# Two attention layers on eight cores: named PSUM banks for rings, a new order of steps, a transposed residual

## The chip, the cores and the metric
One Trainium2 chip, 8 cores. Each core computes one batch element alone, with the same program; nothing passes between cores. The metric is the device time of the slowest core in microseconds (us).

## The reference, cut to what matters
All float32. For one batch element: `x` is 112 x 256, the context `y` 375 x 256. The first layer is a decoder block with 16 heads of 16 channels:

```
n1  = layernorm(x; ln1);  q, k, v = split(n1 @ sa_wqkv)
P   = softmax(mask(q k^T / 16))            # 112 x 112 per head, causal and padding
r   = x + (P v) @ sa_wproj + sa_bproj
q2  = layernorm(r; ln2) @ ed_wq;  k2, v2 = split(layernorm(y; ln2) @ ed_wkv)
r   = r + (softmax(q2 k2^T / 16) v2) @ ed_wproj + ed_bproj     # 112 x 375 per head
r   = r + relu(layernorm(x; ln3) @ ff_w1 + ff_b1) @ ff_w2 + ff_b2
```

The second layer is attention with one head of 256 channels from `r` to `y`, no scale: queries `r Wq^T + bq`, keys `y Wk^T + bk`, values `y Wv^T + bv`, scores set to -1e9 where an integer mask is 0, softmax over 375, and `r` is added.

## The kernel before, in words
Everything stays in SBUF; the weights are loaded once, 16 loads in a fixed order on SP's queue (L268), two small ones on ScalarE's. The context is handled in three blocks of 125 rows. No loop is tiled further: the work is some 164 named steps, and the list `STEPS`, written out in the code, gives one order for them. Every engine walks the same list and does its own part of each step, in that order; semaphores hold an engine until what it needs is there. So a step's place sets what it is queued behind on each engine.

TensorE's steps: `warm` (bf16 matmuls of zeros), `x_T` (transpose of the normalized x), `sa_pre` (the causal mask put into a score tile), `qkv` and `qka` (q and k of the two halves of the channels), `sa_s` (all self-attention scores), `sa_PT` (transpose of the probabilities of four heads, four transposes), `sa_pv` (values), `sa_R` (the reciprocal sums spread over channels), `sa_proj`, `ln2_T`, `q2a`/`q2v`, `xs_T`, `k2`, `v2`, `x_s g i` (the scores of one of 16 heads against the context), `x_PT g i` (its probabilities transposed, three transposes), `x_pv`, `x_R`, `ffn_up` (8), `ffn_dn` (2), `x_half` and `x_proj`, and for the second layer `k1`, `v1`, `q1`, `l1_fill`, `l1_s`, `l1_r2`, `l1_pT`, `l1_out`. A head's scores use 32 rows of the array, and the four heads of a `g` use four different sets of rows (L753).

VectorE takes row minima (`sa_min`, `x_min`; the scores are kept negated), subtracts (`sa_sub`), sums (`sa_sum`), does the statistics and the reciprocals, and moves tiles from PSUM to SBUF. ScalarE does the exponentials (`sa_exp`, `x_exp`, `l1_exp`), `y_hat`, and moves the other tiles. Which of the two evicts a tile is fixed for some steps and given by the set `BY_DVE` for the kinds in `EITHER`. GpSimd makes constants and three reciprocal roots.

PSUM has eight banks, one tile each: a ring of four for scores (`ringS`), one bank for tiles that ScalarE evicts (`ringA`), a ring of two for those that VectorE evicts (`ringV`), and one (`pvb`) for warm-ups and values. A tile of a ring may be written when the tile one turn of the ring before has been evicted (`to_act`, `to_dve`, `to_scores`). The residual of the first attention, `res`, goes into the output's accumulation as a matmul with the identity (L788), and `x_r2` adds the sum of two biases.

Of the kernel before, what the change touches and what calls it, by code (L numbers as in the profile page):

```python
# [7 lines left out]
F32 = mybir.dt.float32  # L8
# [29 lines left out]

SR, AR, VR = 4, 1, 2
# [29 lines left out]
EITHER = ("k1", "v1", "v2", "ffn_up", "k2", "xs_T", "sa_PT", "sa_R", "x_PT", "x_R", "q1", "l1_pT")  # L69
# [7 lines left out]
L1_TILE = R2_TILE + 1  # L77


def numbered(tiles, dve):  # L80
# [6 lines left out]
    return first  # L87


def build_program(nc):  # L90
# [22 lines left out]

    a_first = numbered(TO_ACT, False)
    v_first = numbered(TO_DVE, True)

    with ExitStack() as ctx:
# [77 lines left out]
        bsum = sb("bsum", [P, CC])  # L195
        r2T = sb("r2T", [P, CC, T])
# [59 lines left out]
        def scores(n):  # L256
            return ringS[:, n % SR, :]
# [8 lines left out]
        def _(sp):  # L266
# [21 lines left out]
            load_weight("wq1", wq1, wq1_d)  # L288
# [36 lines left out]
        def _(act):  # L325
# [7 lines left out]
            def tile(s):  # L333
                act.wait_ge(a_filled, a_first[s] + 1)
                return ringA[:, a_first[s] % AR, :]
# [5 lines left out]
            for s in STEPS:  # L341
# [36 lines left out]
                if kind == "x_exp":  # L378
                    n = G * g + int(args[1])
                    c, l = quad(g)  # L380
                    act.wait_ge(xmin_set, n + 1)
                    act.activation(xp[:, n, :], scores(X_TILE + n)[0:T, 0:J], ACT.Exp, bias=xmin[:, n:n + 1], scale=-1.0,  # L382
                                   accum_out=per_head(total["x"])[:, c, int(args[1]), l:l + 1]).then_inc(s_emptied, 1)
# [31 lines left out]
        def _(dve):  # L415
            def tile(s):
                dve.wait_ge(v_filled, v_first[s] + 1)
                return ringV[:, v_first[s] % VR, :]
# [30 lines left out]
            for s in STEPS:  # L449
# [163 lines left out]
        def _(pe):  # L613
# [40 lines left out]
            def turn(s, src):  # L654
                tr(to_act(s)[:, 0:T], src[:, 0:P], identf[0:T, 0:T]).then_inc(a_filled, 1)
# [272 lines left out]
```

## Time and profile before
| | us |
|---|---|
| median of 3 runs | 64.22 (64.05 to 65.3) |
| the profiled execution | 64.04 |
| its span, slowest core | 62.2 (all cores 61.3 to 62.2) |
| TensorE busy | 55.6 (89%) |
| VectorE busy | 40.8 (66%) |
| ScalarE busy | 25.1 (40%) |
| loads move | until about 23 us |

The profile is of one execution, on its slowest core. "PE" is TensorE's matmul side and "PEld" its weight loads, DVE VectorE, ACT ScalarE, POOL GpSimd. An fp32 matmul leaves two records, a transpose one. The end of a matmul record is modelled and includes its way through the pipe, so records overlap; the chain shows their pitch. A ring's name in a row is the tile pool written or read.

### The profile page before, as it was taken

What the parts mean: (1) busy time and instruction counts of PE and PEld (TensorE: products, weight loads), DVE (VectorE), ACT (ScalarE), POOL (GpSimd) and SP (SyncE); (2) the same over time, 40 slices, a digit from 0 to 9 for tenths busy, and PEclk for the clock granted to TensorE, in tenths of its full rate; (3) what the DMA queues carried; (4) which work ended last, traced back from release to release, by engine and by line L of the source; (5) the groups of instructions that cost most, each with busy time, mean ns of one, the idle gap of its engine ahead of it and who ended that gap; (6) DMA issues with size and microseconds to landing.
All of it is one profiled execution on the core that took longest, in us unless ns stands there. A gap on an engine that the chain in (4) does not pass through costs nothing.

```text
span 62.2 us, 1309 instructions; the slowest of 8 cores (61.3 to 62.2 us)
## 1 busy us (share of the span) xinstructions
PE 55.6 (89%) x466; PEld 40.5 (65%) x466; DVE 40.8 (66%) x111; ACT 25.1 (40%) x73; POOL 3.5 (6%) x15
## 2 busy tenths in 40 slices
PE   2999799987889699999999999998999999998920
PEld 0334495967588475395666496766899979776900
DVE  2992339699999897543799997979634412455230
ACT  0800404098755201322395987919720010118100
POOL 5402000500000000300000000000000000000000
PEclk9999999999999999999999999999999999999998
DMA  0798989999999950000000000000000000000002
GB/s 0 199 214 263 286 282 287 325 318 248 343 379 303 369 220 20 0 0 0 0 0 11 5 0 0 0 0 11 0 0 0 0 0 0 0 11 0 0 5 69
DMA packets 2664, 6.48 MB, mean 104 GB/s; under 512 B 434, under 2 KB 882, under 8 KB 2402
## 3 DMA queue, kind: packets, MB, share of 16 engines
q1 hardware_dynamic: 2512, 6.39, 34.1%
q8 instruction: 4, 0.07, 0.4%
q10 hardware_dynamic: 146, 0.01, 0.2%
q14 instruction: 2, 0.02, 0.1%
HBM read 6.28 MB, written 0.11 MB: 103 GB/s over the span
## 4 chain that ended last, share of the span: by engine, by line
PE 76%; DVE 17%; issue 2%; DVEq 1%
PE ringV L651 12%; PE pvb L670 9%; PE ringS L753 7%; PE ringV L759 6%; PE ringS L787 6%; PE ringA L826 4%; PE ringV L826 4%; PE ringA L651 4%; DVE smin L512 4%; PE ringA L759 4%; DVE total_sa L521 3%; DVE sd L516 3%; PE ringS L772 2%; PE pvb L772 2%; PE ringS L855 2%
## 5 line engine op out<-in xcount | busy, mean ns | idle before, releaser
L382 ACT ACTIVATE xp<-ringS,xmin 112x375 f32<-112x375 f32 x16 | 9.1, 574 | 4.8 <-DVE xmin L539 4.7
L539 DVE TENSOR_REDUCE xmin<-ringS 112x1 f32<-112x375 f32 x16 | 8.0, 541 | 1.9 <-PE ringS L753 1.8
L591 DVE COPY xpT<-ringV 125x336 f32<-125x336 f32 x11 | 5.3, 501 | 2.2 <-PE ringV L759 2.2
L670 PE MATMUL pvb<-warm 128*128 128x512 bf16 x14 | 5.5, 559 | 1.2 <-DVE warm L448 1.2
L759 PE MATMUL ringV<-identf,xp 112*125 112x112 f32 x33 | 5.1, 277 | 0.0
L759 PEld LDWEIGHTS ringV<-identf,xp 112*125 112x125 f32 x33 | 4.4, 190 | 1.1 <-DVE xpT L591 0.8
L753 PE MATMUL ringS<-k2T,q2m 32*112 32x375 f32 x32 | 4.5, 518 | 0.0
L670 PEld LDWEIGHTS pvb<-warm 128*128 128x128 bf16 x14 | 1.7, 131 | 3.6 <-issue 2.2
L787 PE MATMUL ringS<-hT,w_sb 128*128 128x112 f32 x32 | 3.9, 275 | 0.0
L787 PEld LDWEIGHTS ringS<-hT,w_sb 128*128 128x128 f32 x32 | 3.7, 192 | 0.0
L651 PE MATMUL ringV<-x3T,w_sb 128*128 128x112 f32 x20 | 3.1, 279 | 0.3 <-DVE k2T L582 0.3
L382 ACT ACTIVATION_READ_ACCUMULATOR xp<-ringS,xmin 112x1 f32 x16 | 3.2, 199 | 0.0
L313 POOL TENSOR_TENSOR rstd<-veps,half 112x1 f32<-112x1 f32 (+1 forms) x3 | 2.0, 655 | 21.1 <-DVE veps L429 21.1
L759 PEld LDWEIGHTS ringA<-identf,xp 112*125 112x125 f32 x15 | 2.0, 187 | 1.6 <-ACT xpT L385 1.1
L651 PEld LDWEIGHTS ringV<-x3T,w_sb 128*128 128x128 f32 x20 | 2.6, 191 | 0.5 <-DVE k2T L582 0.5
L651 PE MATMUL ringV<-yT_sb,wkT_sb 128*128 128x375 f32 x8 | 2.9, 482 | 0.0
L512 DVE TENSOR_REDUCE smin<-ringS 112x4 f32<-112x452 f32 x4 | 2.5, 624 | 0.5 <-PE ringS L700 0.5
L759 PE MATMUL ringA<-identf,xp 112*125 112x112 f32 x15 | 2.7, 291 | 0.0
L516 DVE TENSOR_TENSOR sd<-smin,ringS 112x448 f32<-112x448 f32 x4 | 2.4, 610 | 0.0
L385 ACT COPY xpT<-ringA 125x336 f32<-125x336 f32 x5 | 2.2, 437 | 0.5 <-PE ringA L759 0.4
L521 DVE TENSOR_REDUCE total_sa<-sp 112x4 f32<-112x448 f32 x4 | 2.3, 608 | 0.0
L409 ACT ACTIVATE l1p<-ringS,l1min 112x125 f32<-112x125 f32 x3 | 1.1, 361 | 2.6 <-DVE l1min L566 2.6
(160 smaller groups left out, 104.8 us busy)
## 6 DMA issues: line engine op xcount, KB each, us to landing
w_sb<-w SPq DMA_DIRECT2D x2, 1024.0 KB, 11.4
wqk_sb<-wqk SPq DMA_DIRECT2D x1, 512.0 KB, 5.4
wproj_sb<-wproj SPq DMA_DIRECT2D x2, 256.0 KB, 9.8
wq_sb<-wq SPq DMA_DIRECT2D x2, 256.0 KB, 12.0
wkv_sb<-wkv SPq DMA_DIRECT2D x1, 512.0 KB, 12.2
y_in<-y SPq DMA_DIRECT2D x1, 384.0 KB, 5.8
yT_sb<-yT SPq DMA_DIRECT2D x1, 375.0 KB, 10.7
wv_sb<-wv SPq DMA_DIRECT2D x1, 256.0 KB, 9.7
```

What stands on the lines that cost most here:

```text
L382: act.activation(xp[:, n, :], scores(X_TILE + n)[0:T, 0:J], ACT.Exp, bias=xmin[:, n:n + 1], scale=-1.0, accum_out=per_head(total["x"])[:, ...
L512: dve.tensor_reduce(smin[:, g, :], scores(g)[0:T, 0:G * TW].rearrange("t (i s) -> t i s", i=G), AX.X, ALU.min).then_inc(smin_set, 1)
L516: dve.tensor_tensor(sd[:, g, :, :], smin[:, g, :].unsqueeze(2).to_broadcast([T, G, T]), scores(g)[0:T, 0:G * TW].rearrange("t (i s) -> t i ...
L521: dve.tensor_reduce(per_head(total["sa"])[:, :, g, :], sp_[:, g, :].rearrange("t (c l s) -> t c l s", c=CC, l=2), AX.X, ALU.add)\
L539: dve.tensor_reduce(xmin[:, n:n + 1], scores(X_TILE + n)[0:T, 0:J], AX.X, ALU.min).then_inc(xmin_set, 1)
L591: dve.tensor_copy(xpT[:, G * g + int(args[1]), :], tile(s)[0:JC, 0:NJ * T]).then_inc(v_emptied, 1)
L651: last = mm(t, wt[:, c, c0:c0 + P], rhs[:, c, :], start=(c == 0), stop=(c == CC - 1))
L670: mm(pvb[:, :], warm[:, 0:P], warm[:, :], start=True, stop=True)
L753: mm(t[0:T, 0:J], q2m[rows, c, l, :], k2T[rows, c, :], start=True, stop=True).then_inc(s_filled, 1)
L759: last = tr(t[0:JC, T * j:T * j + T], xp[:, n, JC * j:JC * j + JC], identf[0:T, 0:T])
L787: mm(t[:, T * g:T * g + T], w2[:, f, P * g:P * g + P], hT[:, f, :], start=(g == f == 0), stop=False)
L826: last = mm(t[0:JC, 0:C], src[:, c, JC * g:JC * g + JC], wt[:, c, c0:c0 + C], start=(c == 0), stop=(c == CC - 1))
```

## The change
Eight banks are one pool. Each of the 90 tiles has its bank by a written list (`BANK`), and a tile waits only for the eviction of the tile that had the bank last. The order of the steps, the set `BY_DVE` and the order of the loads are new. The residual is transposed (`res_T`, two transposes, one evicted by each engine, the biases added there) and added in `x_r2`, in place of the two matmuls with the identity. The buffers `vz` and `v2z` are cleared only in the 32 of 64 columns that the values don't fill, and the constants' step is split (`zero_v2`, `zero_v`, `sums`, `parity`, `identb`).

```diff
-SR, AR, VR = 4, 1, 2
+BANKS = 8
 STEPS = [s.strip() for s in """
-    consts, warm 10, x_stats, sa_pre 0, hide, sa_pre 1, sa_pre 2, x_hat, x_T, sa_pre 3, qkv, qka, y_stats, warm 4,
-    sa_s 0 1 2 3, sa_min 0, ffn_up 5, y_bias, y_hat, sa_min 1, sa_sub 0, sa_min 2, ffn_up 0, sa_sub 1, ffn_up 7,
-    sa_min 3, sa_sub 2, ffn_up 4, sa_exp 0, sa_sub 3, v, sa_exp 1, ffn_up 3, sa_exp 2, sa_sum 0, sa_exp 3, sa_PT 0,
-    sa_PT 1, sa_PT 3, sa_sum 1, sa_PT 2, sa_sum 2, sa_sum 3, sa_rs, ffn_up 2, xs_T 1, xs_T 0, sa_mul, sa_pv 0,
-    sa_pv 1, sa_R, xb, k1 0, sa_proj, ln2_stats, k2 0, ln2_hat, k2 1, ln2_T, ffn_up 1, q2a, q2v, x_min 0 0,
-    x_min 0 1, v2 1, x_s 0 0, x_exp 0 0, x_min 0 2, x_s 0 1, x_s 0 2, x_exp 0 1, x_exp 0 2, x_s 0 3, x_min 0 3,
-    v2 0, k1 1, x_PT 0 0, x_exp 0 3, x_s 1 0, x_s 1 1, x_min 1 0, x_s 1 2, x_min 1 1, x_exp 1 0, x_exp 1 1,
-    x_PT 0 1, x_min 1 2, v2 2, x_s 1 3, x_min 1 3, x_exp 1 2, x_s 2 0, x_min 2 0, x_PT 0 2, x_PT 1 0, ffn_up 6,
-    x_rs 0, x_exp 1 3, x_PT 0 3, x_exp 2 0, x_exp 2 1, x_s 2 1, x_min 2 1, x_s 2 2, x_exp 2 2, x_s 2 3, x_exp 2 3,
-    x_PT 1 1, x_min 2 2, x_min 2 3, x_PT 1 3, x_exp 3 0, x_PT 1 2, x_pv 0, x_PT 2 0, x_s 3 0, x_s 3 1, x_s 3 2,
-    x_min 3 0, x_s 3 3, x_PT 2 3, x_min 3 1, x_exp 3 1, x_PT 2 1, x_PT 2 2, x_min 3 2, x_min 3 3, x_exp 3 2, x_pv 1,
-    x_pv 2, x_exp 3 3, x_R 0, x_PT 3 1, x_PT 3 0, ffn_dn 0, masks, x_PT 3 2, x_PT 3 3, ffn_dn 1, x_mul 0, x_R 1,
-    x_rs 1, x_mul 1, x_pv 3, x_r2, x_half, x_proj, v1 0, q1 0, q1 1, l1_fill, l1_exp 0, l1_min, l1_s, l1_exp 1,
-    l1_r2, l1_exp 2, v1 1, v1 2, l1_pT 1, l1_pT 0, l1_rs, l1_pT 2, l1_out""".split(",")]
-BY_DVE = {"ffn_up 0", "ffn_up 1", "ffn_up 2", "ffn_up 4", "ffn_up 6", "k1 0", "k1 1", "k2 1", "l1_pT 0", "l1_pT 1",
-          "q1 0", "q1 1", "sa_PT 0", "sa_PT 3", "v1 1", "v2 1", "v2 2", "x_PT 0 0", "x_PT 0 1", "x_PT 1 0", "x_PT 1 2",
-          "x_PT 1 3", "x_PT 2 0", "x_PT 2 1", "x_PT 2 2", "x_PT 3 1", "x_PT 3 2", "x_PT 3 3", "x_R 0", "xs_T 1"}
+    zero_v2, zero_v, x_stats, hide, warm 10, x_hat, x_T, sa_pre 0, sums, parity, sa_pre 1, sa_pre 2, qkv, qka,
+    warm 4, sa_pre 3, sa_s 0 1 2 3, y_stats, y_hat, sa_min 0, sa_exp 0, y_bias, sa_min 1, k1 0, k1 1, sa_min 2,
+    sa_sub 0, sa_exp 1, sa_exp 2, sa_sub 1, sa_min 3, sa_sub 2, sa_sub 3, sa_sum 0, sa_sum 1, sa_sum 2, sa_sum 3,
+    sa_rs, v, v1 0, sa_exp 3, xs_T 0, sa_PT 1, sa_PT 0, sa_PT 2, sa_PT 3, ffn_up 2, ffn_up 0, sa_mul, xs_T 1, sa_R,
+    sa_pv 0, sa_pv 1, xb, ffn_up 4, sa_proj, ln2_stats, k2 1, k2 0, ln2_hat, ln2_T, res_T 1, res_T 0, ffn_up 6, q2v,
+    identb, q2a, ffn_up 3, x_exp 0 0, ffn_up 7, x_s 0 0, x_exp 0 1, x_s 0 1, x_s 0 2, x_min 0 0, x_min 0 1, x_s 0 3,
+    ffn_up 1, x_min 0 2, x_exp 0 2, x_min 0 3, v2 0, x_min 1 0, x_min 1 1, x_s 1 0, x_s 1 1, x_exp 0 3, x_exp 1 0,
+    x_s 1 2, x_exp 1 1, x_s 1 3, v2 1, x_exp 1 2, x_min 1 2, x_min 1 3, x_exp 1 3, v2 2, x_exp 2 0, x_s 2 0,
+    x_s 2 1, x_min 2 0, x_s 2 2, x_exp 2 1, x_min 2 1, x_exp 2 2, x_s 2 3, ffn_up 5, x_min 2 2, x_PT 0 3, x_PT 0 0,
+    x_min 2 3, x_PT 0 2, x_exp 2 3, x_PT 1 3, x_PT 2 0, x_PT 1 0, x_PT 0 1, x_PT 2 1, x_PT 1 1, x_PT 1 2, x_PT 2 2,
+    x_PT 2 3, x_s 3 0, x_exp 3 0, x_s 3 1, x_min 3 0, x_s 3 2, x_s 3 3, x_pv 0, x_pv 1, x_min 3 1, x_pv 2,
+    x_exp 3 1, x_PT 3 0, x_rs 0, x_exp 3 2, x_min 3 2, x_min 3 3, x_R 0, x_PT 3 1, x_exp 3 3, ffn_dn 0, x_rs 1,
+    masks, x_PT 3 2, x_mul 0, x_PT 3 3, x_R 1, x_mul 1, ffn_dn 1, x_pv 3, x_r2, l1_exp 0, x_half, x_proj, l1_fill,
+    q1 0, l1_exp 1, q1 1, l1_s, l1_min, v1 1, l1_exp 2, v1 2, l1_pT 0, l1_pT 1, l1_rs, l1_r2, l1_pT 2, l1_out""".split(",")]
+BY_DVE = {"ffn_up 0", "ffn_up 1", "ffn_up 3", "ffn_up 4", "ffn_up 5", "ffn_up 7", "q1 0", "q1 1", "res_T 0", "v1 0",
+          "v1 1", "v1 2", "v2 0", "v2 1", "v2 2", "x_PT 0 2", "x_PT 0 3", "x_PT 1 0", "x_PT 1 1", "x_PT 1 3",
+          "x_PT 2 3", "x_PT 3 1", "x_R 1", "xs_T 0"}
+BANK = """
+    0 1 2 3 4 5 6 7 0 1 2 6 7 0 3 4 2 6 5 1 4 2 6 5 1 7 0 2 3 6 4 5 1 7 0 2 6 3 5 4 1 7 0 2 6 7 3 5 0 4 1 5 2 6 0 7
+    3 6 4 1 0 5 7 3 6 2 1 4 0 7 5 3 2 6 1 4 2 1 0 6 7 2 5 0 1 3 4 7 2 5""".split()
...
+    tiles = [(s, k) for s in STEPS for k in range(len(tiles_of(s)))]
+    bank = {t: int(b) for t, b in zip(tiles, BANK)}
...
             load("x", x_in[:, :], x)
             load_weight("wqk", wqk, wqk_d)
             load_weight("y", y_in, y)
-            load_weight("w1", w1, w1_d)
-            load_weight("wproj2", wproj2, wproj2_d)
-            load_weight("wv", wv, wv_d)
-            load_weight("wq2", wq2, wq2_d)
-            load_weight("wproj", wproj, wproj_d)
-            load_weight("rows", brow, rows)
-            load("mask", mk_in[:, :], mask)
             load_weight("wkT", wkT, wkT_d)
             load_weight("yT", yT, yT_d)
+            load_weight("wv", wv, wv_d)
             load_weight("wvT", wvT, wvT_d)
+            load_weight("w1", w1, w1_d)
+            load_weight("rows", brow, rows)
+            load_weight("wq2", wq2, wq2_d)
             load_weight("wkv2", wkv2, wkv2_d)
+            load_weight("wproj", wproj, wproj_d)
+            load_weight("wproj2", wproj2, wproj2_d)
+            load("mask", mk_in[:, :], mask)
+            load_weight("wq1", wq1, wq1_d)
             load_weight("w2", w2, w2_d)
-            load_weight("wq1", wq1, wq1_d)
...
-                if s == "consts":
-                    dve.memset(v2z[:, :, :, :], 0.0).then_inc(consts["v2z"], 1)
-                    dve.memset(vz[:, :, :], 0.0).then_inc(consts["vz"], 1)
+                if s == "zero_v":
+                    dve.memset(vz[:, :, D:D + W], 0.0).then_inc(consts["vz"], 1)
+                if s == "zero_v2":
+                    dve.memset(v2z[:, :, :, D:D + W], 0.0).then_inc(consts["v2z"], 1)
...
                 if kind == "x_r2":
                     dve.wait_ge(s_filled, R2_TILE + 1)
-                    dve.wait_ge(bsum_set, 1)
-                    dve.tensor_tensor(r2T[:, :, :], scores(R2_TILE)[:, 0:CC * T].rearrange("p (c t) -> p c t", c=CC),
-                                      bsum[:, :].unsqueeze(2).to_broadcast([P, CC, T]), ALU.add).then_inc(s_emptied, 1)
+                    for c in range(CC):
+                        dve.wait_ge(*emptied(f"res_T {c}"))
+                    dve.tensor_tensor(r2T[:, :, :].rearrange("p c t -> p (c t)"), counted_tile(R2_TILE)[:, 0:CC * T],
+                                      resT[:, :, :].rearrange("p c t -> p (c t)"), ALU.add).then_inc(s_emptied, 1)
...
+                if s in BY_DVE and kind == "res_T":
+                    t = tile(s)
+                    dve.wait_ge(bsum_set, 1)
+                    dve.tensor_scalar(resT[:, g, :], t[:, 0:T], bsum[:, g:g + 1], None, ALU.add).then_inc(v_emptied, 1)
...
-            def to_dve(s, k=0):
-                n = v_first[s] + k
-                if n >= VR:
-                    pe.wait_ge(v_emptied, n - VR + 1)
-                return ringV[:, n % VR, :]
...
+            def begin(s, k=0):
+
+                n = tiles.index((s, k))
+                b = bank[s, k]
+                for o, i in [t for t in tiles[:n] if bank[t] == b][-1:]:
+                    whose = tiles_of(o)[i]
+                    if whose == "act":
+                        pe.wait_ge(a_emptied, a_first[o] + 1)
+                    if whose == "dve":
+                        pe.wait_ge(v_emptied, v_first[o] + 1)
+                    if whose == "counted":
+                        pe.wait_ge(s_emptied, COUNTED[o] + 1)
+                    if whose == "values":
+                        pe.wait_ge(aT_set[VALUES[o]], 1)
+                return psum[:, b, :]
...
-                    after_dve("sa_proj")
                     for f in range(FC):
                         mm(t[:, T * g:T * g + T], w2[:, f, P * g:P * g + P], hT[:, f, :], start=(g == f == 0), stop=False)
-                    mm(t[:, T * g:T * g + T], res[:, P * g:P * g + P], identf[0:T, 0:T], start=False, stop=False)
+                if kind == "res_T":
+                    t = begin(s)
+                    after_dve("sa_proj")
+                    tr(t[:, 0:T], res[:, P * g:P * g + P], identf[0:T, 0:T]).then_inc(filled(s), 1)
```

## Rows read from the trace of the kernel before

**Rows 1.** The page: busy time of each engine; 40 slices, clock and loads.
```profile
PE 55.6 (89%) x466; PEld 40.5 (65%) x466; DVE 40.8 (66%) x111; ACT 25.1 (40%) x73; POOL 3.5 (6%) x15
...
PEclk9999999999999999999999999999999999999998
...
GB/s 0 199 214 263 286 282 287 325 318 248 343 379 303 369 220 20 0 0 0 0 0 11 5 0 0 0 0 11 0 0 0 0 0 0 0 11 0 0 5 69
```

**Rows 2.** Waits of TensorE: who waited for whom, us in total, times, longest.
```profile
PE ringA L660 <- DVE rs_wide_sa L442: 0.5, 1, 0.5
...
PE ringV L708 <- DVE hT L605: 0.2, 1, 0.2
```

**Rows 3.** The chain of waits in order: start us, us on the chain, what.
```profile
1.19 4.45 PE pvb L670 x10
5.64 1.13 PE ringS L691 x3
...
7.71 1.15 PE ringV L651 x8
8.85 0.89 PE ringA L651 x8
9.74 0.86 PE pvb L670 x4
10.61 1.06 PE ringS L700 x32
...
23.44 1.26 PE ringA L651 x4
...
28.20 0.88 PE ringV L826 x4
29.08 0.84 PE ringS L753 x8
29.92 1.06 PE ringA L826 x4
...
34.77 0.82 PE ringS L753 x4
...
38.58 0.66 PE ringV L759 x6
39.23 0.71 PE pvb L772 x24
...
45.17 1.79 PE ringS L787 x16
46.96 0.22 PE ringS L788 x2
...
50.66 1.23 PE ringS L798 x8
...
57.97 1.29 PE ringV L874 x10
```

**Rows 4.** Timeline of VectorE, the start: start us, us, what.
```profile
1.40 1.34 DVE L457 MEMSET v2z<- 125x1536 f32 x1 [0.27 <-issue]
...
5.16 0.41 DVE L435 TENSOR_SCALAR xhat<-x_in,mv,rstd 112x256 f32<-112x256 f32 x1 [0.45 <-POOL rstd L313]
```

**Rows 5.** DMA issues: tensor, queue, count, KB, us from issue to landing.
```profile
yT_sb<-yT SPq DMA_DIRECT2D x1, 375.0 KB, 10.7
```

**Rows 6.** Timeline of VectorE and ScalarE, later stretches.
```profile
12.55 1.57 ACT L365 ACTIVATE yhat<-y_in,ybias,rstd 125x256 f32<-125x256 f32 x3
...
18.47 1.66 DVE L521 TENSOR_REDUCE total_sa<-sp 112x4 f32<-112x448 f32 x3
...
25.43 0.41 DVE L435 TENSOR_SCALAR rhat<-res,mv,rstd 112x256 f32<-112x256 f32 x1 [0.66 <-POOL rstd L313]
...
31.18 0.99 DVE L539 TENSOR_REDUCE xmin<-ringS 112x1 f32<-112x375 f32 x2
```

**Rows 7.** A stretch: length, busy us (instructions) by engine, TensorE clock, DMA.
```profile
29.00:41.40 12.40, 12.37 (x101) 7.97 (x100) 10.26 (x24) 8.70 (x28) 0.00 (x0) 1.00 0.01 2
```

More of the change, by code:

```diff
@@ L70 @@
+BY_DVE = {"ffn_up 0", "ffn_up 1", "ffn_up 3", "ffn_up 4", "ffn_up 5", "ffn_up 7", "q1 0", "q1 1", "res_T 0", "v1 0",
+          "v1 1", "v1 2", "v2 0", "v2 1", "v2 2", "x_PT 0 2", "x_PT 0 3", "x_PT 1 0", "x_PT 1 1", "x_PT 1 3",
+          "x_PT 2 3", "x_PT 3 1", "x_R 1", "xs_T 0"}
+EITHER = ("k1", "v1", "v2", "ffn_up", "k2", "xs_T", "sa_PT", "sa_R", "x_PT", "x_R", "res_T", "q1", "l1_pT")
 TO_ACT = {n: 1 for n in ("x_T", "qka", "ln2_T", "q2a")}
@@ L77 @@
 L1_TILE = R2_TILE + 1
+COUNTED = {f"sa_pre {n}": n for n in range(NG)} | {f"x_s {n // G} {n % G}": X_TILE + n for n in range(H)} | {
+    "x_pv 2": PV_TILE, "ffn_dn 0": R2_TILE, "l1_fill": L1_TILE}
+VALUES = {"sa_pv 0": "sa", "x_pv 0": "x"}
+BANK = """
+    0 1 2 3 4 5 6 7 0 1 2 6 7 0 3 4 2 6 5 1 4 2 6 5 1 7 0 2 3 6 4 5 1 7 0 2 6 3 5 4 1 7 0 2 6 7 3 5 0 4 1 5 2 6 0 7
+    3 6 4 1 0 5 7 3 6 2 1 4 0 7 5 3 2 6 1 4 2 1 0 6 7 2 5 0 1 3 4 7 2 5""".split()
 def numbered(tiles, dve):
@@ L87, in numbered, with tiles_of @@
     return first
+def tiles_of(s):
+    kind = s.split()[0]
+    if kind in EITHER:
+        return ["dve" if s in BY_DVE else "act"]
+    if kind == "warm":
+        return ["pe"]
+    if s in COUNTED:
+        return ["counted"]
+    if s in VALUES:
+        return ["values"]
+    return ["act"] * TO_ACT.get(kind, 0) + ["dve"] * TO_DVE.get(kind, 0)
 def build_program(nc):
@@ L254, in quad, with counted_tile, values_tile @@
             return g // 2, g % 2
-        def scores(n):
-            return ringS[:, n % SR, :]
+        def counted_tile(n):
+            return psum[:, bank[next(s for s in COUNTED if COUNTED[s] == n), 0], :]
+        def values_tile(a):
+            return psum[:, bank[next(s for s in VALUES if VALUES[s] == a), 0], :]
         def per_head(a):
@@ L334, in tile @@
                 act.wait_ge(a_filled, a_first[s] + 1)
-                return ringA[:, a_first[s] % AR, :]
+                return psum[:, bank[s, 0], :]
             def affine(dst, t, g, b):
@@ L381, in _ @@
                     act.wait_ge(xmin_set, n + 1)
-                    act.activation(xp[:, n, :], scores(X_TILE + n)[0:T, 0:J], ACT.Exp, bias=xmin[:, n:n + 1], scale=-1.0,
+                    act.activation(xp[:, n, :], counted_tile(X_TILE + n)[0:T, 0:J], ACT.Exp, bias=xmin[:, n:n + 1], scale=-1.0,
                                    accum_out=per_head(total["x"])[:, c, int(args[1]), l:l + 1]).then_inc(s_emptied, 1)
@@ L417, in tile @@
                 dve.wait_ge(v_filled, v_first[s] + 1)
-                return ringV[:, v_first[s] % VR, :]
+                return psum[:, bank[s, len(tiles_of(s)) - 1], :]
             def layer_stats(n, src, p, lo):
@@ L488, in _ @@
                     dve.tensor_tensor(xb[:, :], x_in[:, :], brow[:, 0, :], ALU.add).then_inc(xb_set, 1)
+                if s == "sums":
+                    dve.wait_ge(loaded["cols"], 16)
                     dve.tensor_tensor(bsum[:, :], chan[:, BED, :], chan[:, BF2, :], ALU.add).then_inc(bsum_set, 1)
@@ L538, in _ @@
                     dve.wait_ge(s_filled, X_TILE + n + 1)
-                    dve.tensor_reduce(xmin[:, n:n + 1], scores(X_TILE + n)[0:T, 0:J], AX.X, ALU.min).then_inc(xmin_set, 1)
+                    dve.tensor_reduce(xmin[:, n:n + 1], counted_tile(X_TILE + n)[0:T, 0:J], AX.X, ALU.min).then_inc(xmin_set, 1)
                 if kind == "x_rs":
@@ L565, in _ @@
                     dve.wait_ge(s_filled, L1_TILE + 1)
-                    dve.tensor_reduce(l1min[:, :], scores(L1_TILE)[0:T, 0:J], AX.X, ALU.min).then_inc(l1min_set, 1)
+                    dve.tensor_reduce(l1min[:, :], counted_tile(L1_TILE)[0:T, 0:J], AX.X, ALU.min).then_inc(l1min_set, 1)
                 if kind == "l1_rs":
@@ L577, in _ @@
                         lo, hi = P * n, P * n + P
-                        dve.scalar_tensor_tensor(out=result[:, lo:hi], in0=ringV[0:T, (v_first[s] + n) % VR, 0:P],
+                        dve.scalar_tensor_tensor(out=result[:, lo:hi], in0=psum[0:T, bank[s, n], 0:P],
                                                  scalar=l1rs[:, :], in1=r2b[:, lo:hi], op0=ALU.mult, op1=ALU.add)\
@@ L667, in _ @@
                 if kind == "warm":
+                    t = begin(s)
                     for _ in range(g):
-                        mm(pvb[:, :], warm[:, 0:P], warm[:, :], start=True, stop=True)
+                        mm(t, warm[:, 0:P], warm[:, :], start=True, stop=True)
                 if kind == "x_T":
@@ L677, in _ @@
                     pe.wait_ge(loaded["wqk"], 16)
-                    t = to_act(s) if kind == "qka" else to_dve(s)
+                    t = begin(s)
                     for w in range(2):
@@ L699, in _ @@
                         for n in (int(v) for v in args):
-                            last = mm(scores(n)[0:T, TW * i:TW * i + T], qm[32 * n:32 * n + 32, c, l, :],
+                            last = mm(counted_tile(n)[0:T, TW * i:TW * i + T], qm[32 * n:32 * n + 32, c, l, :],
                                       kT[32 * n:32 * n + 32, c, :], start=False, stop=(i == G - 1))
@@ L797, in _ @@
                     for o in range(CC):
-                        last = mm(scores(R2_TILE)[:, T * o:T * o + T], wproj2[:, c, P * o:P * o + P], aT["x"][:, c, :],
+                        last = mm(counted_tile(R2_TILE)[:, T * o:T * o + T], wproj2[:, c, P * o:P * o + P], aT["x"][:, c, :],
                                   start=False, stop=(c == o == CC - 1))
@@ L854, in _ @@
                         after(f"q1 {c}")
-                        last = mm(scores(L1_TILE)[0:T, 0:J], q1T[:, c, :], k1T[:, c, :], start=False, stop=(c == CC - 1))
+                        last = mm(counted_tile(L1_TILE)[0:T, 0:J], q1T[:, c, :], k1T[:, c, :], start=False, stop=(c == CC - 1))
                     last.then_inc(s_filled, 1)
                 if kind == "l1_r2":
-                    t = to_dve(s)
+                    t = begin(s)
                     pe.wait_ge(s_emptied, R2_TILE + 1)
@@ L867, in _ @@
                 if kind == "l1_out":
-                    halves = [to_dve(s, n) for n in range(CC)]
+                    halves = [begin(s, n) for n in range(CC)]
                     for j in range(NJ):
```

83 lines of the change are left out of this document (39 added, 44 removed).

## The prediction
> **What bounds the kernel now.** I read the page first, then the waits, the chain, and the timeline of single stretches. On the page TensorE is busy 89% of 62.2 us, VectorE 66%, ScalarE 40% [rows 1]. TensorE starts at 1.19 and its last instruction ends at 59.25; what follows (two results, the store) is not touched. The chain runs 76% over TensorE [rows 3]. So the question is how far TensorE's 58.06 us lie above its bare work. The waits of TensorE are nine rows: one for the first memset, then eight of 0.5 to 0.2 us that sum to 2.6 (the first and the last of the eight stand in [rows 2]). Each costs more than its gap, for the next weights aren't loaded and the pipe is empty: the chain gives eight matmul records 1.15 us behind a wait, 0.89 without one [rows 3]. A last loss is in the cross-attention scores: two `x_s` in a row take 0.82 us and four take 0.84, for their four row groups overlap; what follows pays some 0.18 more (the `v2` projection takes 1.06 behind scores, 0.88 otherwise) [rows 3]. So a group of scores costs 1.0 whether it holds two or four.
>
> **Bare work.** I price every TensorE step with chain rows of stretches that don't wait [rows 3]: 14 warm-ups 5.3 (4.45 and 0.86); `x_T` 0.38; 4 `sa_pre` at 0.38; `qkv`, `qka` 1.78; `sa_s` 1.06; 2 `k1`, 2 `k2` at 1.26; 8 `ffn_up` at 0.445; `v`, 3 `v1`, 3 `v2` and `sa_proj` at 0.88; 83 transposes at 0.11 (16 `x_PT` of three, 4 `sa_PT` of four, 19 others) 9.1; 4 `x_pv` 2.84; `sa_pv`, 32 records of that kind, 0.97; 2 `ffn_dn` 3.58; `x_half` and `x_proj` 1.23; 2 `q1`, 2 `q2` like `ffn_up` 1.8; `l1_s` like a `k1` 1.26, with the bf16 `l1_fill` ahead 1.4; `l1_out` 1.29. With four groups of scores (4.08) the changed order adds up to about 52.0. The old one has five groups (`x_s 1 3` was joined to `x_s 2 0`, `x_s 2 1` came later), +1.02, and adds the residual by a matmul with the identity, 0.22 for each half where a transpose takes 0.11, +0.22 [rows 3]: 53.3. So before loses 58.06 - 53.3 = 4.8 us in waits. The change removes 1.2 us of work for sure. The rest of the forecast is what its waits come to.
>
> **The new order, stage by stage.** *Start.* VectorE clears 768 + 256 elements a partition where it cleared 1536 + 512, 1.34 us for the larger [rows 4]. At the same rate that is half of it less; if 32-element runs cost as much as the whole, nothing. It doesn't matter: `xhat` ended at 5.57 [rows 4], the warm-ups at 5.64 [rows 3]. What counts is that `x_T` now comes ahead of three `sa_pre`: they fill the 0.35 us in which TensorE waited for x1T. `qkv` starts at 5.64 + 0.38 + 1.13 = 7.15 for 7.71. `sums` and `parity` (4 small VectorE steps, 0.8 us) sit between x3T, done near 7.0, and `qkv`'s eviction at 8.1: covered; without cover they'd move `sa_s` by what they exceed. `sa_pre 3` goes behind the warm-ups, so `sa_s` ends at 11.3 for 11.67.
>
> *Loads.* `k1` now runs at 11.3, so wkT and yT move to fourth and fifth place of SP's queue. yT landed 10.7 us after its issue at 7.4 [rows 5], at 18.1, when the slices of the page add up to 4.7 MB; its place in the queue was at 4.2 MB. So a load lands some 0.5 MB behind its place. Its new place is 1.7 MB; 2.2 MB have moved at 10.2 us: 1.1 us of margin. w1 lands by this near 15.3 (used at 18), wkv2 18.2 (used 21.8), wproj 18.9 (used 21), w2 last near 23 as before. No cost.
>
> *Self-attention, 11.3 to `sa_proj`.* TensorE: `k1`, `k1`, `v`, `v1 0`, `xs_T 0` to 15.9, then `sa_PT 1`, which needs the second exp. ScalarE: `y_hat` from 12.05 for 1.57, exp 0, both `k1` (0.6 each; it evicted none before), exp 1 at 16.0 (`y_hat` by its row, an exp taken like a sum, 0.55 [rows 6]). Gap 0.1. It then evicts all four `sa_PT` (0.5 each) to 19.0, `ffn_up 2`, `xs_T 1`, `sa_R` to 20.3: ScalarE is full here. VectorE: 4 minima, 4 subtractions, 4 sums at 0.55 [rows 6], reciprocals to 18.4, `v` 18.8, `v1 0`, `xs_T 0` 19.8, `ffn_up 0`. TensorE reaches `sa_pv` at 19.4 (last `sa_PT` 19.0, `v` 18.8: margins 0.4 and 0.6), and `sa_proj` waits for the product to 21.0, gap 0.2. Before it started there at 22.42, with 0.8 us less work of later stages done.
>
> *To the scores.* `k2 1`, `k2 0` end at 24.3; `rhat`, which ended at 25.84 [rows 6], 2.36 us behind the start of `sa_proj`'s eviction, ends at 24.4: gap 0.1. The k2T copy on ScalarE is ahead of xqT: `q2v` waits 0.1. The two residual transposes' evictions (0.35 each, one on each engine) are hidden here by `ffn_up 6`. `x_s 0 0` at 27.3 for 29.08.
>
> *Scores and transposes.* VectorE is the tightest: minima at a pitch of 0.46 to 0.5 [rows 6], copies 0.44: 12 minima, 6 `x_PT`, 3 `v2`, 2 `ffn_up` make 9.9 us from 28.1, so it is level with TensorE's 11.3 from 27.3. ScalarE's exps follow the minima. Walking the named banks: `x_s 2 2` wants the bank of `v2 1`, free at 32.2, wanted at 32.35; `x_PT 1 3` that of `ffn_up 5`, free at 34.75, wanted at 34.8; `x_PT 0 1`, `x_PT 1 1`, `x_s 3 3` come within 0.1 of theirs. I leave 0.3 for the lot. `x_s 3` ends at 38.75 for 41.38.
>
> *Values and projections.* `x_exp 3 2` now stands behind the eviction of `x_PT 3 0` on ScalarE, and that tile is made after three `x_pv`: the exp starts at 42.0, `x_exp 3 3` ends at 43.6. `ffn_dn 0` (1.79 us [rows 3]) holds TensorE to 43.65, so this is hidden; `ffn_dn 1` hides `x_R 1`. `x_proj` ends at 48.15 for 51.88.
>
> *Tail.* `v1 0` no longer stands between `x_proj` and `q1`, and `l1_fill` alone covers `r2T`: a gap of 0.35, and 0.15 ahead of `l1_s`, as q1T has no `l1_fill` beside it. At `l1_out`, whose two banks are those of `q1 1` and `v1 1`, 0.1. The moved `l1_r2` is hidden by these.
>
> **Sum.** Gaps 1.4 us, in eleven waits (one in self-attention and one at `sa_proj`, two before the scores, four at the banks, three in the tail); a missed weight load is another 0.1 each, my estimate of the load alone, from a refill of 0.26 of which some 0.16 is the last matmul's end that the gap leaves out: 1.1. TensorE ends at 1.19 + 52.0 + 2.5 = 55.7 for 59.25: -3.5 us. The profiled execution took 64.04 (its span 62.2 and 1.84 around it), so 60.5; the median of the runs shown is 0.18 above it: 60.7 us.
>
> A bound from both sides for what no row shows: a wait on a named bank may cost nothing beyond the eviction (1.1 less, 59.6 us), or a full 0.26, as behind x1T (1.15 for 0.89), for each of the eleven (1.8 more, 62.5). I take the 0.1 because the bank is usually free early.
>
> **The rule against it.** Before, TensorE's longest run of transposes only is three tiles, nine instructions, 1.0 us at the row's price [rows 3], and the granted clock stays at 1.00, the 2.4 GHz level, over the whole stretch [rows 7]. The new order has thirty-six in a row, 4 us. The Trainium skill (TensorE: Matmul & The Clock Gate, Part 4: PE-mode transpose) says that transposes don't count as work for the clock. By that rule the clock would fall to 1.2 GHz in this run; no row here shows one that long.
>
> **Rivals.**
> (a) *Evictions pace scores and transposes.* VectorE and ScalarE take whole durations (0.54, 0.50, 0.57) rather than pitches: VectorE's 23 steps make 11.4 us, not 9.9, and TensorE waits at each tile. For it: VectorE is at 10.3 busy of 12.4 us here already. Costs 1 to 1.5 us: 62.0. It shows as TensorE waits on minima and copies from 30 to 39. Chance 0.15.
> (b) *Gains are given back within 2%.* The full refills of the bound together with (a): 62.9 to 64. Chance 0.06.
> (c) *Slower: the clock falls* in the run of transposes at 34 to 38 and stays at 1.2 GHz. Each us of packed work done there takes two. The gain of 3.5 is used up after 3.5 us of it, and the time is past +2% (65.5) after 4.8, that is if it holds from 37 over `x_s 3`, three `x_pv` and into `ffn_dn`. It is 67.3 if it holds to the end of `ffn_dn 0`, 6.6 us on. Against it: 1.00 in every stretch, and VectorE-made gaps no longer than 0.5. Chance 0.05; a shorter fall lands in (b).
> (d) *The pool does nothing*: most of the eight waits were for data (x1T, exp, 1/sum), only four for a ring's slot (about 1.2 us). The gain then comes from the order, and the time is that of the forecast; this is about the reason, not the number.
>
> **Numbers.** Forecast 0.74 (59.5 to 61.5), (a) 0.15, (b) 0.06, (c) 0.05. The range that holds eight in ten takes in most of (a): 59.4 to 62.5. A measurement of this kernel tells about 2% (1.3 us) from no change: faster means below 62.9. Forecast, and nearly all of (a): 0.87; within 2%: 0.08; slower: 0.05.
>
> **What would show it.** Right: `x_s` as four groups of eight records; `qkv` near 7.15; `x_s 0 0` near 27.3; `x_proj`'s end near 48; a wait of some 0.3 between `x_proj` and `q1`; the clock at 1.00. Wrong: waits on xpT or xmin that sum to over 1 us; `k1 0` waiting for yT at 11.3; ScalarE late for `sa_pv`; `x_exp 3 3` ending after `ffn_dn 0`; a clock below 1 after 34 us.

## The result

| | before | changed |
|---|---|---|
| median, us | 64.30 (64.05 to 65.3, 4 runs) | 59.92 (59.57 to 60.35, 4 runs) |
| ratio, 95% interval | | 0.933 (0.928 to 0.939) |
| profiled execution | 64.04 | 59.91 |
| span, slowest core | 62.2 | 58.1 |
| TensorE's last end on the chain of waits | 59.25 | 55.17 |

4.4 us faster; 60.7 was forecast, in a range of 59.4 to 62.5. Two further sessions gave ratios of 0.934 and 0.933.

The page of the changed kernel (first line of part 1, clock and loads of part 2; against [rows 1]):

```profile
PE 52.2 (90%) x464; PEld 39.2 (67%) x464; DVE 36.8 (63%) x105; ACT 27.7 (48%) x81; POOL 3.5 (6%) x15
...
PEclk9999999999999999999999999999999999999999
...
GB/s 0 109 104 282 305 286 268 333 335 309 272 320 289 335 286 345 152 11 0 0 0 17 0 0 0 0 0 11 0 0 0 0 0 0 0 11 0 0 19 60
```

TensorE's share hardly moved, 89 to 90%: it was and is the bound. Its busy time fell by 3.4 us, from 55.6 to 52.2; the rest of the 4.1 by which it ends earlier is idle time. The chain of waits of the changed kernel (start us, us on the chain, what), from `sa_proj` on; it answers to [rows 3]:

```profile
7.01 13.85 DMA wproj_sb<-wproj
20.86 0.09 issue
20.95 1.09 PE psum L770 x4
22.04 2.53 PE psum L687 x8
...
24.90 0.19 PE psum L828 x2
25.09 2.58 PE psum L687 x20
27.68 0.83 PE psum L791 x8
28.51 0.63 PE psum L687 x4
...
32.76 0.83 PE psum L791 x8
...
34.22 3.93 PE psum L797 x36
38.15 0.83 PE psum L791 x8
38.98 1.86 PE psum L810 x72
...
46.91 1.24 PE psum L838 x8
48.16 0.02 issue
48.18 0.40 DVE r2T L591
...
48.72 1.12 PE psum L687 x8
...
53.84 1.33 PE psum L914 x10
```

From 20.95 to 48.16 the chain never leaves TensorE. Scores stand in groups of eight records, 0.83 us each, and twelve `x_PT` run as 36 transposes in 3.93 us, 0.109 each. The chain no longer starts at the warm-up, as before, but at a load. The waits of TensorE say why (who waited for whom, us in total, times, longest; against [rows 2]):

```profile
PE psum L707 <- DVE warm L477: 1.2, 1, 1.2
PE psum L687 <- DMA wqk_sb<-wqk: 0.7, 1, 0.7
PE psum L687 <- DVE r2T L591: 0.4, 1, 0.4
PE psum L687 <- issue: 0.4, 1, 0.4
PE psum L770 <- DMA wproj_sb<-wproj: 0.3, 1, 0.3
PE psum L914 <- ACT p1T L441: 0.2, 1, 0.2
```

Behind the warm-up there are five, 1.9 us in all, where there were eight of 2.6. None is for a bank. Three are for loads: wqk, yT ("issue" at 11.39; yT was issued at 2.59 and took 8.7 us, so it landed at 11.3), and wproj. On the four cores of this execution that don't wait for wqk, 1, 3, 5 and 6, TensorE ends 0.8 to 1.4 us earlier than on this one.

The start of TensorE's timeline (start us, us, what; in brackets the idle time before it and what ended it):
```profile
1.19 4.11 PE L707 MATMUL psum<-warm 128*128 128x512 bf16 x10 [1.19 <-DVE warm L477]
...
5.53 0.74 PE L728 MATMUL psum<-hide,spot 128*112 128x452 bf16 x3
6.97 2.01 PE L687 MATMUL psum<-x1T,wqk_sb 128*128 128x112 f32 x16 [0.70 <-DMA wqk_sb<-wqk]
```
The three `sa_pre` take 0.74 us, and their end is at 6.27. In the kernel before, three took 1.13 [rows 3].

### The profile page after: what moved, and what is told of

Its sections match the earlier page's. It is cut to its first block, busy times and chain, and to the rows that moved or that the text cites. A ratio compares the mean times of both kernels' runs of the same rounds, so it can differ in the third digit from the quotient of the medians.

```text
span 58.1 us, 1311 instructions; the slowest of 8 cores (56.7 to 58.1 us)
## 1 busy us (share of the span) xinstructions
PE 52.2 (90%) x464; PEld 39.2 (67%) x464; DVE 36.8 (63%) x105; ACT 27.7 (48%) x81; POOL 3.5 (6%) x15
## 4 chain that ended last, share of the span: by engine, by line
PE 57%; DMA 24%; SPq 10%; issue 2%; DVE 1%; ACT 1%; DVEq 1%
DMA wproj_sb<-wproj 24%; PE psum L687 13%; SPq L293 10%; PE psum L797 9%; PE psum L866 8%; PE psum L824 6%; PE psum L791 6%; PE psum L810 4%; PE psum L895 3%; PE psum L914 2%; PE psum L838 2%; PE psum L770 2%; ACT p1T L441 1%; DVE r2T L591 1%; DVE result L614 1%
## 5 line engine op out<-in xcount | busy, mean ns | idle before, releaser
L407 ACT ACTIVATE xp<-psum,xmin 112x375 f32<-112x375 f32 x16 | 9.1, 573 | 2.9 <-DVE xmin L574 2.7
L574 DVE TENSOR_REDUCE xmin<-psum 112x1 f32<-112x375 f32 x16 | 8.1, 542 | 0.8 <-PE psum L791 0.8
L707 PE MATMUL psum<-warm 128*128 128x512 bf16 x14 | 5.1, 532 | 1.2 <-DVE warm L477 1.2
L797 PE MATMUL psum<-identf,xp 112*125 112x112 f32 x48 | 5.9, 274 | 0.0
L797 PEld LDWEIGHTS psum<-identf,xp 112*125 112x125 f32 x48 | 5.6, 189 | 0.2 <-issue 0.2
L687 PEld LDWEIGHTS psum<-x3T,w_sb 128*128 128x128 f32 x32 | 4.0, 191 | 1.4 <-DVE hT L641 0.5
L687 PE MATMUL psum<-x3T,w_sb 128*128 128x112 f32 x32 | 4.9, 285 | 0.0
L824 PE MATMUL psum<-hT,w_sb 128*128 128x112 f32 x32 | 4.0, 277 | 0.0
L824 PEld LDWEIGHTS psum<-hT,w_sb 128*128 128x128 f32 x32 | 3.7, 192 | 0.1
L791 PE MATMUL psum<-k2T,q2m 32*112 32x375 f32 x32 | 3.6, 519 | 0.0
## 6 DMA issues: line engine op xcount, KB each, us to landing
wkv_sb<-wkv SPq DMA_DIRECT2D x1, 512.0 KB, 13.5
wproj_sb<-wproj SPq DMA_DIRECT2D x2, 256.0 KB, 13.9
```

The costliest lines, as they stand in the source:

```text
L407: act.activation(xp[:, n, :], counted_tile(X_TILE + n)[0:T, 0:J], ACT.Exp, bias=xmin[:, n:n + 1], scale=-1.0, accum_out=per_head(total["x" ...
L574: dve.tensor_reduce(xmin[:, n:n + 1], counted_tile(X_TILE + n)[0:T, 0:J], AX.X, ALU.min).then_inc(xmin_set, 1)
L687: last = mm(t, wt[:, c, c0:c0 + P], rhs[:, c, :], start=(c == 0), stop=(c == CC - 1))
L707: mm(t, warm[:, 0:P], warm[:, :], start=True, stop=True)
L791: mm(t[0:T, 0:J], q2m[rows, c, l, :], k2T[rows, c, :], start=True, stop=True).then_inc(s_filled, 1)
L797: last = tr(t[0:JC, T * j:T * j + T], xp[:, n, JC * j:JC * j + JC], identf[0:T, 0:T])
```

## Experiments
Each is the changed kernel with the edit shown. Ratios are to the kernel before; beside the changed kernel's 0.933 a difference of about 0.006 can be told. Lines are of each run's slowest core.

**The order on rings.** The tiles are put in the old rings; order, loads and evictors stay.
```diff
-BANK = """ 0 1 2 3 4 5 6 7 0 1 2 6 7 ... """
+# counted tiles: number % 4; ScalarE's tiles: 4; VectorE's: 5 and 6 in turn; warm-ups and values: 7
```


> The changed kernel with its order, loads and evictors, but its 90 tiles put in the old rings by number: four banks for scores, one for ScalarE's tiles, two for VectorE's, one for warm-ups and values; the waits follow from that. Theory (the named banks carry the order): ScalarE's four sa_PT and its six x_PT of the long run each wait for the eviction ahead in their one bank, so a tile costs about 0.9 us for 0.45, 2 us in self-attention and 2 in the transposes, and the third group of scores waits for exp 1 3, 1 us: 64 to 66 us. Rival (the pool does nothing, the order alone gains): 60 to 60.5 us.

88.86 us, ratio 1.379 (1.369 to 1.388), far beyond what was expected. Waits of TensorE, the first three:
```profile
PE psum L797 <- ACT xpT L410: 2.0, 5, 0.5
PE psum L687 <- ACT k1T L421: 2.0, 1, 2.0
PE psum L745 <- ACT spT L400: 1.9, 3, 0.6
```
The named tiles wait as expected, `sa_PT` 0.62 us each for the one bank of ScalarE. All waits behind the warm-up add up to 13.9 us against 1.9. But the span grew by 29, and TensorE's busy time from 52.2 to 69.2 for the same matmuls. Stretches of it (length, busy us of PE, PEld, DVE, ACT, POOL, granted clock, DMA share, GB/s):
```profile
22.00:32.00 10.00, 6.75 (x50) 5.07 (x52) 1.00 (x2) 3.50 (x7) 0.00 (x0) 0.67 0.15 61
...
45.00:47.00 2.00, 2.00 (x11) 0.73 (x10) 0.40 (x2) 0.00 (x0) 0.00 (x0) 0.50 0.03 8
```
0.50 is the 1.2 GHz level. Between 15 and 66 us the clock stood at 0.50 in four stretches with 22.2 us of busy TensorE in them; at the upper level these would have taken about half, so by this estimate some 11 of the 17 us are the clock's. Part of the rest is the end of the last matmul ahead of each wait, some 0.16 us each, which the records count as busy. The expectation priced the waits and left out what they do to the clock. The run keeps the new evictors, which give ScalarE's one bank more tiles than the old ones did; the new order on rings with the old evictors was not run.

**The pool with the old order.** Named banks, transposed residual and half clears; order, loads and evictors of before.
```diff
-    (the changed STEPS, BY_DVE, loads)
+    (those of before, res_T 1 and res_T 0 behind ln2_T; consts as zero_v2, zero_v, identb, parity; sums behind xb)
+    each tile in the bank whose last tile is evicted earliest in the list
```


> The pool of named banks, the transposed residual and the half clears with the OLD order of steps, old order of loads and old evictors; a tile takes the bank whose last tile is evicted earliest in the list. Theory (four of the eight waits were for a ring's slot, 1.2 us, and 0.1 of refill each; the residual 0.2): 62.4 to 62.8 us. Rival (the pool does nothing): 64.0. Rival (the pool is all, the order nothing): 60 to 60.5.

64.59 us, ratio 1.003 (1.000 to 1.007). The rival holds, the pool does nothing by itself, and the theory misses by 2 us. Waits of TensorE behind the warm-up, the first four:
```profile
PE psum L690 <- issue: 1.0, 1, 1.0
PE psum L699 <- DVE rs_wide_sa L474: 0.6, 1, 0.6
PE psum L748 <- ACT sp L401: 0.6, 1, 0.6
PE psum L917 <- ACT p1T L444: 0.4, 1, 0.4
```
No wait for a slot is left. They became waits for data: the one for an exp grew from 0.26 to 0.61, that for the reciprocal sums from 0.52 to 0.63. The first one is `ffn_up 5` at 11.6, whose weights, w1, come fourth in the old queue. In the kernel before six of the eight cores have that wait too, 0.6 to 1.2 us; the core whose rows the prediction read, core 2, is not among them. So the old order of loads has a price too, and what the new one gives by itself was not measured.

**The old evictors.** Old `BY_DVE` (and `res_T 0`) in the changed order.
```diff
-BY_DVE = {"ffn_up 0", "ffn_up 1", "ffn_up 3", "ffn_up 4", "ffn_up 5", "ffn_up 7", "q1 0", ...}
+BY_DVE = (the set of before) | {"res_T 0"}
```


> The changed kernel with the old division of evictions (the old set for VectorE, and half of the residual), banks and order as changed. Theory (VectorE and ScalarE are level with TensorE between 11 and 20 us and between 28 and 39, so the division counts): VectorE gets both k1 and two sa_PT ahead of its subtractions, the exps come 1.2 us later, and in the long run of transposes it has eight tiles for six; 61.5 to 62.5 us. Rival (TensorE bounds everywhere, evictions have room): 60.2 or less.

64.35 us, ratio 1.000 (0.996 to 1.004): the whole gain is gone. The list of banks was left as made for the new evictors; one made for the old ones might save a part, which was not run. The direction was right, the size twice what was expected. Waits of TensorE behind the warm-up:
```profile
PE psum L848 <- DVE spT L625: 1.1, 1, 1.1
PE psum L799 <- ACT hT L428: 1.1, 1, 1.1
PE psum L689 <- DMA wqk_sb<-wqk: 0.9, 1, 0.9
PE psum L747 <- ACT sp L400: 0.9, 2, 0.7
```
Chain points: `sa_proj` starts at 24.14 for 20.95, TensorE ends at 59.62 for 55.17. Of these 4.45 us, 3.2 are lost ahead of `sa_proj`, where the expectation had VectorE late, though by 1.2; and it had not seen that `ffn_up 5`'s eviction, now on ScalarE behind the exps, holds a bank that the run of transposes wants.

**A group of scores split.** `x_s 2 2` and `x_s 2 3` behind `ffn_up 5`, banks kept.
```diff
-    x_s 2 1, x_min 2 0, x_s 2 2, ..., x_exp 2 2, x_s 2 3, ffn_up 5, x_min 2 2,
+    x_s 2 1, x_min 2 0, ..., x_exp 2 2, ffn_up 5, x_s 2 2, x_s 2 3, x_min 2 2,
```


> The changed kernel with the third group of four scores split in two: x_s 2 2 and x_s 2 3 are moved behind ffn_up 5. Theory (a group costs 0.83 and 0.18 behind it whether it holds two or four, since the four heads overlap in the array): TensorE's work grows by 1.0 us, and as it bounds here, so does the time, 60.7 to 61.2. Rival (each x_s has its own price, 0.4, and the order of them matters little): under 0.3 us more.

61.02 us, ratio 0.948 (0.943 to 0.953), +0.97 us on the changed kernel in the same session (60.05). The chain:
```profile
32.89 0.82 PE psum L792 x4
33.70 0.63 PE psum L688 x4
34.33 0.82 PE psum L792 x4
```
Two heads cost what four do, as in [rows 3]. The price of a group is shown, and with it one of the gain's terms.

**wqk on ScalarE's queue, and wproj earlier.**
```diff
-            load_weight("wqk", wqk, wqk_d)
+            act.dma_start(wqk[:, :, :].rearrange("p c n -> p (c n)"), wqk_d).then_inc(loaded["wqk"], 16)   # ahead of cols
```


> The changed kernel with the load of wqk issued first on ScalarE's queue (0.74 us) and no longer second on SP's (1.18), so that y, wkT, yT and all behind are issued 0.45 earlier too; the two small loads go 0.4 later. Theory (in the profile of the changed kernel four of eight cores wait 0.4 to 0.9 us for wqk at the first projection, core 4 also 0.4 for yT and 0.3 for wproj, so the loads are late on the cores that end last): 0.3 to 0.5 us less than the changed kernel, ratio near 0.926. Rival (the wait is absorbed by later ones, or the loads only share the same bandwidth otherwise): no difference.

> As wqk_on_act, and wq2 loaded behind wproj and not ahead of wkv2: wproj, which landed at 20.86 when sa_proj was ready at 20.7, comes some 0.26 MB, 0.8 us, earlier. Theory (wproj binds on the slowest core only): 0.1 to 0.2 us less than wqk_on_act. Rival: the same as wqk_on_act.

The second run also loads wq2 behind wproj. 64.33 us, ratio 0.997 (0.993 to 1.001), and 64.35 us, 0.990 (0.982 to 0.997). The first theory falls, it is off by more than 4 us. The second run can't be told from the first, as its rival had it. Of wqk_on_act, what core 3, the slowest, waited for, its DMA issues (KB, us to landing), and stretches as above:
```profile
PE psum L691 <- DVE xhat L464: 3.4, 1, 3.4
```
```profile
x_in<-x SPq DMA_DIRECT2D x1, 112.0 KB, 4.7
...
chan<-cols ACTq DMA_DIRECT2D x1, 14.0 KB, 7.0
```
```profile
5.00:8.40 3.40, 0.04 (x1) 0.00 (x0) 1.37 (x5) 0.00 (x0) 0.55 (x1) 0.90 0.96 254
8.40:9.90 1.50, 1.46 (x5) 1.16 (x6) 0.74 (x4) 0.78 (x2) 0.00 (x0) 0.50 0.90 246
9.97:13.50 3.53, 3.53 (x18) 3.49 (x17) 1.99 (x9) 0.00 (x0) 0.00 (x0) 0.50 1.05 331
```
x took 4.7 us to land for 2.5, though it is first on SP's queue as before: wqk, issued at the same time on the other, shares the engines with it. The Trainium skill (DMA: Bandwidth & Descriptors, Issuing engines are not separate DMA queues) says that loads issued by different engines run on the same 16 DMA engines and interleave, and this trace agrees: on the eight cores x took 3.0 to 4.8 us, for 2.2 to 2.9 in the changed kernel. The 14 KB behind wqk took 7.0 us, and pad, behind that, held `hide` and so xhat. TensorE stood for 3.4 us, and the clock was at 0.50 when it went on, until past 13.5.

**Paced loads.** y and all behind it are issued when x has landed; wq2 behind wproj.
```diff
             load_weight("wqk", wqk, wqk_d)
+            sp.wait_ge(loaded["x"], 16)
             load_weight("y", y_in, y)
```


> The changed kernel with one more wait on SP's queue: y and all loads behind it are issued once x has landed (3.2 us), so that wqk (512 KB) has the DMA engines to itself; wq2 is loaded behind wproj. Theory (wqk was late, at 6.9, since y and wkT shared the engines with it; 0.5 MB ahead of the others is moved by 3.2 us anyway): wqk lands by 6.2, the wait of 0.4 to 0.9 us at the first projection goes, 0.2 to 0.5 us less, ratio 0.926 to 0.929. Rival (the engines run dry: y and yT come later than before by up to 1 us, and the first k1 waits): 60.3 to 60.8.

59.68 us, ratio 0.928 (0.923 to 0.932). It is the fastest of the versions, but the interval overlaps the changed kernel's (0.928 to 0.937 in the session before), so a gain is not shown. The mechanism isn't either: wqk took 4.8 to 5.9 us on the eight cores, for 4.5 to 6.1, so the lateness of wqk is not shown to come from y; three cores still wait for it, one of them 0.9 us, for four cores before. The wait for wproj is gone from the profile, that for yT is there (0.5 us on core 4). What delays wqk stays open. In the changed kernel, on the four cores that wait for it the loads move only 74 to 119 GB/s from 1.5 to 4.4 us; on the others they move about 300 in one of the two slices of that stretch.

**Residual by a matmul.** `res_T` out, the identity matmuls of before back in.
```diff
-                if kind == "res_T": ...
+                    mm(t[:, T * g:T * g + T], res[:, P * g:P * g + P], identf[0:T, 0:T], start=False, stop=False)
```


> The changed kernel with the residual added as before, by a matmul with the identity for each half, and no res_T. Theory (a matmul takes 0.22 us where a transpose takes 0.11, both on TensorE, which has no slack): 0.2 us more, 60.2 to 60.3, ratio up by 0.003. Rival (ScalarE and VectorE lose two evictions in a tight stretch, which is worth as much): no difference or less.

60.65 us, ratio 0.942 (0.937 to 0.947), some 0.5 us more, with an interval that just touches the changed kernel's. The chain has the matmuls, and a wait ahead of `q2v` that the transposes had covered:
```profile
24.50 0.47 ACT k2T L386
24.97 0.35 ACT xqT L363
25.33 0.24 issue
25.57 2.01 PE psum L686 x16
...
46.22 0.22 PE psum L825 x2
```
By the rows that is two times 0.22 us for one time 0.19, and about 0.2 of wait.

**Whole clears.** `vz` and `v2z` cleared whole.
```diff
-                    dve.memset(v2z[:, :, :, D:D + W], 0.0)...
+                    dve.memset(v2z[:, :, :, :], 0.0)...
```


> The changed kernel with vz and v2z cleared whole. Theory (the clears, 0.97 us and at most twice that, run from 1.24 us and x lands at 3.25, so the statistics start when they did): no difference, ratio 0.933. Rival (they push the statistics, as they did before): 0.2 to 0.5 us more.

60.12 us, ratio 0.935 (0.930 to 0.940): no difference. The statistics start at 3.20, with the half clears at 3.25. The half clears in the changed kernel's timeline of VectorE:
```profile
1.24 0.70 DVE L488 MEMSET v2z<- 125x768 f32 x1
...
1.95 0.27 DVE L486 MEMSET vz<- 112x256 f32 x1
```
Half the elements, half the time, runs of 32 or not [rows 4]; and it buys nothing.

**Masks ahead of `x_T`.** `sa_pre 0` to `2` back ahead of it.
```diff
-    x_hat, x_T, sa_pre 0, sums, parity, sa_pre 1, sa_pre 2, qkv,
+    x_hat, sa_pre 0, sa_pre 1, sa_pre 2, x_T, sums, parity, qkv,
```


> The changed kernel with the three mask matmuls ahead of x_T again. Theory (they fill the wait for x1T when behind it): the wait of 0.35 us is back where wqk is early, and nothing changes on the cores that wait for wqk to 7 us anyway; 0.1 to 0.4 us more. Rival (wqk's landing alone sets the first projection on the slowest core): no difference.

60.22 us, ratio 0.936 (0.929 to 0.943): the time doesn't decide between the two. The cores show both pictures. On the slowest the first projection waited 0.9 us for wqk and started at 7.31, and one more core waited for wqk. On the other six it waited 0.56 us for x1T, for which no core waits in the changed kernel. So the masks do cover that wait; that it shortens the time is not shown.

The changed kernel itself was run twice more beside these.

> The changed kernel once more, as the measure for the three below on the same chip. 59.9 us as before, within 0.3.

> The changed kernel, as the measure for the three below on the same chip: 59.9 to 60.1 us.

60.11 and 60.05 us.

## Why the prediction held, and which steps missed
- **The bound: right. The bare work: 0.9 us too high, in one place.** The forecast priced the warm-ups, `x_T` and three `sa_pre` by core 2 before and had them end at 7.15. On core 4 after they end at 6.27, for the warm-ups took 4.11 for 4.45, `x_T` 0.22 for 0.38 and the masks 0.74 for 1.13. That is no work of the change: in the same execution cores 3 and 5 took 1.19 and 1.34 for the masks. The other prices held in sum. The split group and the residual measured two of them, 0.97 for 1.02 and 0.25 in the rows for 0.22.
- **The walk: right to 0.4 us at every point, twice by luck.** Forecast and profile: first projection 7.15 and 6.97; end of `sa_s` 11.3 and 11.0; `sa_proj` 21.0 and 20.95; first scores 27.3 and 27.68; end of the last scores 38.75 and 38.98; end of `x_proj` 48.15 and 48.16. The first projection is near its forecast since 0.7 us of waiting for wqk, forecast as nothing, filled what the bare work came out short. `sa_proj` waited as forecast, 0.26 for 0.2, but for its weights and not for the product. ScalarE and VectorE were busy 7.5 and 8.8 us of the 9.3 ahead of `sa_proj`, and TensorE waited for neither.
- **"Loads: no cost": failed.** A lag of 0.5 MB was taken from one core's yT. On the core that ends last wqk landed at 6.9, yT at 11.3 for 10.2, wproj at 20.86 for 18.9, and TensorE waited 0.7, 0.4 and 0.3 us for them. wqk's landing had not been looked at at all: on the core that was read it landed 0.6 us ahead of its new use, and two other cores waited 0.5 and 0.6 us for it already before the change.
- **Waits and refills: 2.5 us forecast, about 2.9 measured, made of other parts.** Eleven waits were expected, five came. The 0.3 at the banks did not: the 36 transposes run at 0.109 through twelve tiles. The loads' 1.3 took their place. Beside them, the forecast 0.35 ahead of `q1` was 0.41 and the 0.1 at `l1_out` 0.19: 1.9 in all. Each wait but the last also has its refill, as before: `sa_proj` took 1.09 for 0.88 and the eight records of `q1` 1.12 for 0.89, and with the other three it comes to about 1.0.
- **So the sum is right in part by luck.** TensorE runs from 1.19 to 55.17, 53.98 us; less 2.9 that is 51.1 of work, for 52.0. The work was 0.9 too high and the waits 0.4 too low, which leaves the 0.5 us by which TensorE ended ahead of the forecast 55.7. By the same list the kernel before has 53.3 of work and 4.8 of waits and refills. The 4.1 us of gain between these two cores are then about 1.2 of work removed, 0.9 of the quicker start, and 1.9 of waits and refills.
- **The clock: right that it would hold.** The stretch with all 36 transposes:
```profile
34.00:38.20 4.20, 4.20 (x42) 4.09 (x45) 3.85 (x11) 4.08 (x15) 0.00 (x0) 1.00 0.00 0
```
The granted clock is 1.00, and the scores behind take 0.83 as ever. The rule cited (the Trainium skill, TensorE: Matmul & The Clock Gate, Part 4: PE-mode transpose) would have had it fall; here the measurement decides against it. In the two experiments in which the clock did fall, TensorE had been waiting: for 3.4 us at once, or for 0.6 to 2 us again and again.
- **Rival (a)** didn't occur: no wait for a copy or a minimum between 27 and 48, on any core. The old evictors suggest that it was near: there the run of transposes waits 1.1 us for a bank whose eviction is on the other engine.
- **Rival (d), "the pool does nothing": half right, and its conclusion wrong.** With the old order the pool gives nothing. But its inference that the order alone gains does not hold for this order and these evictors: on rings they take 88.9 us. With the banks taken back, or the evictors, or the order with its loads and evictors, the gain is gone each time, so the changed kernel, as it stands, needs them together. What the order, the evictors or the loads would give alone in the kernel before was not run and stays open.

## What to carry over
Where one engine is busy 90% of the time, list its bare work with packed prices from the chain, and forecast the waits apart from it. Then check each of the two against the trace, and not only their sum: here the list was 0.9 us too high and the waits 0.4 too low, and the sum looked better than either. Read the waits of all cores, not of the slowest alone: a load that is in time on one is 1.2 us late on the next, and a new order moves the slack from the engines to the loads. A schedule, its buffers and its division of work are one design: with the banks taken back the kernel lost 29 us, where the whole change had gained 4.4.

## What the runs showed of the hardware
- A wait can cost more than its length. After 3.4 us of idle TensorE the granted clock was 0.50, and it stayed there from 8.4 to past 13.5 us under full work. In the run on rings, between 22 and 32 us with four waits of 0.6 us and one of 0.8, behind two of 2.0 and 1.7, it was 0.67.
- The first matmuls run at different speeds on different cores of one execution: three `sa_pre` behind the ten warm-ups took 0.74 to 0.76 us on six cores and 1.19 and 1.34 on two.
- Four of the score matmuls on four row groups of the array take 0.83 us, two take 0.82.
- A clear's time goes by its elements, in runs of 32 as in one piece: 0.70 us for 768, 1.34 for 1536.
- The same load lands at different times on different cores: wqk 4.5 to 6.1 us after its issue, in one execution.
- A load of 14 KB queued behind one of 512 KB took 7.0 us, 5.5 to 7.5 on the eight cores, for 2.4 to 3.0 at the head of its queue.
